# First pass of a gated convolution: eight row sums along W of each tile go from VectorE to ScalarE

## What was changed

Of each tile's 56 row sums along W, ScalarE now takes 24 rows instead of 16, GpSimd still 28 (rows 24 to 51 instead of 16 to 43), and VectorE four instead of twelve. The added rows stand in ScalarE's program in `rows(12, AROWS)`, behind the normalisation of the next tile. The scratch buffer JUNK2 grows with AROWS.

```diff
-AROWS, PROWS = 16, 28
+AROWS, PROWS = 24, 28
 TROWS = 16
 DFROM = AROWS + PROWS
```

## What the kernel has to compute

```python
# x: (64, 256, 56, 56) float32, i.e. 8 clips of T = 8 frames
def _branch(x5, w, g, b, axis):                 # x5: (B, T, C, H, W)
    y = jnp.moveaxis(x5, axis, 1)
    p = jnp.stack([y.max(axis=1), y.mean(axis=1)], axis=1)
    z = conv3d(p, w, padding=1)                 # 3x3x3, 2 channels in, 1 out
    mu = z.mean(); var = ((z - mu) ** 2).mean() # over the whole tensor
    z = (z - mu) * lax.rsqrt(var + EPS) * g + b
    return x5 * jnp.moveaxis(sigmoid(z), 1, axis)

x5 = group_norm(x, G=32).reshape(B, T, C, H, W)
out = x + 0.25 * (branch over C + branch over T + branch over H + branch over W)
```

## The kernel as it stood

| | |
|---|---|
| time, median of 3 runs | 3437.99 us (3436.13 to 3439.42) |
| profiled execution | 3434.45 us, span 3432.6 us |
| VectorE (DVE) busy | 3050.4 us, 89% |
| TensorE (PE) busy | 2755.7 us, 80% |
| ScalarE (ACT) busy | 2434.4 us, 71% |
| GpSimd (POOL) busy | 1455.1 us, 42% |

### Profiler output for the unedited kernel

The page is one execution under the profiler, slowest core; times in us unless marked ns, Lnnn a source line. Parts: engine busy times, 40 slices in busy tenths (PEclk is TensorE's granted clock), DMA queues, the critical chain, the costliest instruction groups (busy, mean ns, idle before and its releaser), DMA issues.

```text
span 3432.6 us, 46703 instructions
## 1 busy us (share of the span) xinstructions
PE 2755.7 (80%) x12388; PEld 1763.7 (51%) x12388; DVE 3050.4 (89%) x2850; ACT 2434.4 (71%) x6285; POOL 1455.1 (42%) x1271
## 2 busy tenths in 40 slices
PE   6788998998999999899899998557667566665565
PEld 5566765776676676676576675233233222222222
DVE  6999999899999899899899899229999888888888
ACT  4677677677677676686676786027888688776877
POOL 2698677676677577576676676100000000000000
PEclk8889999999999999999999999778888888888888
DMA  3256676776776675775776764668999999999998
GB/s 127 98 197 211 197 234 202 206 224 207 210 225 203 201 239 185 215 234 169 229 238 178 233 222 142 205 178 350 426 412 412 403 388 383 392 395 395 377 383 357
DMA packets 234130, 899.23 MB, mean 262 GB/s; under 512 B 80407, under 2 KB 144711, under 8 KB 178375
## 3 DMA queue, kind: packets, MB, share of 16 engines
q1 hardware_dynamic: 233079, 893.75, 74.4%
q10 hardware_dynamic: 768, 2.41, 0.2%
HBM read 575.64 MB, written 320.43 MB: 261 GB/s over the span
## 4 chain that ended last, share of the span: by engine, by line
POOL 29%; issue 23%; DMA 17%; ACT 9%; DVE 7%; PE 4%; SPq 1%; POOLq 1%; ACTq 0%; DVEq 0%
POOL S L671 10%; DMA S<-z_d 9%; DMA out<-S 6%; POOL S L684 6%; POOL S L680 5%; ACT S L854 3%; POOL S L677 3%; ACT S L829 3%; POOL S L699 2%; ACT S L879 2%; POOL S L694 2%; DVE S L1107 2%; PE PS L1262 2%; PE PS L1156 2%; DMA S<-p_d 1%
## 5 line engine op out<-in xcount | busy, mean ns | idle before, releaser
L1262 PE MATMUL PS<-S 112*128 112x448 bf16 (+1 forms) x2688 | 686.7, 413 | 400.9 <-DVE S L1107 395.4
L1156 PE MATMUL PS<-S 120*128 120x392 f32 (+3 forms) x2304 | 759.5, 482 | 93.3 <-DMA S<-p_d 93.3
L1181 PE MATMUL PS<-S 128*128 128x224 f32 x3584 | 754.4, 371 | 62.2 <-DMA S<-x 45.8
L1181 PEld LDWEIGHTS PS<-S 128*128 128x128 f32 x3584 | 710.4, 201 | 85.1 <-issue 48.7
L671 POOL TENSOR_TENSOR S<-S 128x2240 f32<-128x2240 f32 x96 | 476.2, 4961 | 511.2 <-DVE S L994 509.5
L1262 PEld LDWEIGHTS PS<-S 112*128 112x128 bf16 (+1 forms) x2688 | 276.7, 111 | 759.5 <-DVE S L1107 451.6
L1156 PEld LDWEIGHTS PS<-S 120*128 120x128 f32 x2304 | 441.5, 197 | 326.8 <-issue 321.4
L759 ACT ACTIVATE S<-S 128x56 bf16<-128x56 f32 x2048 | 484.5, 244 | 6.2 <-issue 6.2
L1112 DVE SCALAR_TENSOR_TENSOR S<-S 128x3136 f32<-128x3136 f32 x128 | 446.0, 3485 | 45.2 <-ACT S L854 41.0
L1107 DVE TENSOR_TENSOR S<-PS,S 128x1344 f32<-128x1344 f32 (+1 forms) x384 | 454.8, 1237 | 12.9 <-PE PS L1262 12.8
L1003 DVE TENSOR_REDUCE S<-S 128x28 f32<-128x1568 f32 x256 | 442.2, 1766 | 0.0
(11 more groups left out here) (113 smaller groups left out, 2837.9 us busy)
## 6 DMA issues: line engine op xcount, KB each, us to landing
S<-x SPq DMA_DIRECT2D x256, 1568.0 KB, 11.7
out<-S SPq DMA_DIRECT2D x128, 1568.0 KB, 17.5
S<-p_d SPq DMA_DIRECT2D x768, 122.5 KB
p_d<-S SPq DMA_DIRECT2D x16, 3360.0 KB, 10.5
S<-p_d SPq DMA_DIRECT2D x192, 140.0 KB
z_d<-S SPq DMA_DIRECT2D x128, 196.0 KB, 9.3
S<-z_d SPq DMA_DIRECT2D x16, 1568.0 KB, 22.4
p_d<-S SPq DMA_DIRECT2D x16, 1344.0 KB, 14.0
```

Of the source, the lines that this page charges most:

```text
L1156: last = nc.tensor.matmul(dst, band_[:, tap, :], src, start=(number == 0), stop=(number == TAPS - 1), skip_group_check=True)
L1181: ins = nc.tensor.matmul(PS[:, HSUM, 0:HB], IDN, V[:, i % SLOTS, ch * HB:(ch + 1) * HB], start=(ch == 0), stop=(ch == HW // HB - 1))
L1262: ins = nc.tensor.matmul(dst, GT[0:k, j % 2, s, :], SELR[0:k, j % ROWS, cols], start=(s == 0), stop=(s == 2))
```

## A guess before measuring

It took VectorE, TensorE and ScalarE as nearly full together in the first pass, with TensorE's 15.3 us a step limiting VectorE's gain. Terms of -38, +28 and +16 us summed to +6: 3444 us, range 3405 to 3478.

## On the chip

Change in run time: +0.65%.

The changed kernel takes 3458.0 us (median of 5 runs, 3455.49 to 3462.18), the kernel before 3437.99 us: a ratio of 1.0065, 95% interval 1.0049 to 1.0082, so 20 us slower. The profiled execution has a span of 3456.9 us against 3432.6 us. Nearly the whole difference is made in the first pass: its last L981 starts at 2162.2 us instead of 2139.8 us, and from there to the last L1107 of the second pass it takes about as long as before (1281.9 us against 1280.0 us).

What follows compares the result with a forecast made beforehand.

Steps and rivals of the forecast that it cites:

- VectorE's saving: VectorE's L1014, reduces cut from 336 to 112 elements: 0.3 to 0.4 us a tile, 38 to 51 us, counted as -38.
- the bound taken from the reduce L1009: VectorE's L1014 at 491 ns apiece, set against 341 ns for L1009's reduce of 112 elements: 0.3 us a tile saved.
- ScalarE's rows in its waits: Eight more row sums behind L800, 1.85 us a tile, 237 us in all, mostly vanishing in ScalarE's waits.
- a late L1213: TensorE's L1213 starts some 0.35 us later in about 80 steps where L776 does not wait for TensorE: +28 us.
- a later copy L814: ScalarE's copy L814 lands later; VectorE's L985 waits for it about 1 us in 16 tiles: +16 us.
- the foreseen 44 us: Cost of ScalarE's added rows: 28 us through TensorE's L1213 and 16 us through VectorE's wait for L814.
- 0.35 us of lateness a step: Assumed later start of TensorE's L1213 where L776 does not wait for TensorE, in about 80 steps: +28 us.
- the two waits on ScalarE: TensorE's later L1213, +28 us, and VectorE's L985 waiting for copy L814, +16 us, entered as separate costs.
- The strongest way to the other side: ScalarE's waits swallow the rows wholly, TensorE's waits for x shrink, VectorE's saving goes through: 3410 us.

## Looking back

### Why the direction was right and the size was not

**The main cause.** The eight added row sums of ScalarE stand behind the normalisation L800 and ahead of the next step's statistics L776, while ScalarE's largest idle time lies elsewhere, at L783. With the same 24 rows on ScalarE and eight of them moved from behind L800 into the wait at L783, the kernel took 0.9947 of the time before instead of 1.0065, 3417.7 instead of 3458.0 us. So neither the number of rows nor ScalarE's busy time (2666.8 us there, 2665.9 us in the changed kernel) is the loss; their place is. The path on which the delay travels is argued from the program and the waits: from ScalarE (L776) to TensorE (L1213, L1214), back to ScalarE (L783, L787, L800) and on to VectorE, and besides that straight to VectorE through L814 and L819. VectorE's waits for ScalarE and TensorE grew by 69 us over the first pass, against 48 us less work of its own.

**VectorE's saving: mechanism right, conversion wrong.** The prediction put VectorE's saving at 38 to 51 us and counted 38 of it as gained. L1014 fell from 491 to 261 ns, 59 us over the pass, more than the bound taken from the reduce L1009 of the same number of elements (341 ns), which writes more and reads them in steps of a row. But in a kernel where VectorE sums four rows, ScalarE still 16, and nobody the other eight, the time fell by only 19 us (ratio 0.9945). VectorE already stood 56.7 us for the normalised tile; relieved, it stood 79.2 us. Its busy time over the span fell by 46.8 us, not by 59, as other instructions of it became slower (L981 from 1812 to 1847 ns). This is the term of the sum that was mis-sized: 38 us for 19.

**ScalarE's rows in its waits: half right.** The prediction said that most of the 1.85 us a tile would vanish in ScalarE's waits, at a cost of 28 us for a late L1213 and 16 us for a later copy L814. With eight rows more on ScalarE and nothing taken from VectorE the kernel became 31 us slower by the ratio (1.0089; 25 us by the medians), so against 232 us of added busy time (2434.4 to 2666.7 us) most did vanish. Set beside the kernel with VectorE relieved alone, the rows cost 1.20 points, 41 us, so the foreseen 44 us were met. That is partly luck: the 28 us rest on 0.35 us of lateness a step that no row shows. In the changed kernel TensorE's waits for L776 at L1213 grew by 13 us in the matmul (9.4 to 22.2) and by 22 us in its weight load (18.1 to 40.3), those for L741 by 13 us, VectorE's at L814 by 38, and what these waits cost is not their sum. Whether the rows cost more once VectorE is faster (41 against 31 us) is not shown, as the difference has an uncertainty of some 15 us.

**Waits entered as costs: the step that was wrong in kind.** The sum added the two waits on ScalarE as separate terms. The wait of L985 for L814 grew by 38 us in the trace, more than twice the 16 foreseen, yet with the copy placed ahead of the rows it was gone (8.8 us) and the time did not fall (ratio 1.0072); the wait for L800 had taken its place, 68.8 to 108.4 us. The same happened with the copy L741, for which TensorE waited 21.7 us: with it made earlier, the ratio was 1.0075. Such a wait shows where the late engine is met, not what made it late. The sum came to +6 us where +20 us was measured (22 by the ratio), and nearly all of the difference is VectorE's gain. The direction was a close call, with chances of 0.47 for slower and 0.37 for faster.

**The strongest way to the other side.** The prediction named 3410 us for the case in which ScalarE's waits swallow the rows whole and VectorE's saving goes through. With the rows put into the wait the kernel took 3417.7 us, as little as with VectorE relieved and no rows added: they are swallowed whole, and a third of VectorE's 59 us goes through. In the order of the change, they come too late for it: ScalarE's wait at L783 fell only from 273.6 to 206.7 us over the pass, and to 71.1 us with the rows in it.

**What stays open.** With the rows moved in the four steps at the ends of the halves alone, the ratio was 1.0037, about a quarter of the way. The rest is made in the twelve steps between, as far as that interval tells; which of them carry most was not tried, nor how much of it goes through TensorE's waits at L1213 and how much straight to VectorE. A third path is small: the loads of x wait for the row sums of the slot that they refill (265 us before, 593 us in the changed kernel, 393 us with the rows in the wait), but TensorE waited 45.8, 48.8 and 41.7 us for x in these three.

### What to carry to other kernels

Before work is moved to the engine with the most idle time, ask where in its program the idle time lies and try the work just ahead of that wait; placed behind the normalisation and ahead of products that others wait for, the same work cost time here (ratio 1.0065) that it did not cost in the wait (0.9947). When three engines pass one tile round in a loop, neither price single waits nor add them: undoing the wait that had grown most, 38 us more than before, gained nothing. And when the fullest engine is relieved, look at what it already waits for: here 59 us of its work were worth 19.

### What was not expected of the hardware

GpSimd's program is the same but for the rows that it reads, and its busy time rose from 1455.1 to 1681.8 us. Its small L694 takes 0.38 us in many tiles, and in others as in this line of the changed kernel:

```profile
1291.92 5.36 POOL L694 TENSOR_SCALAR S<-S 128x56 f32<-128x56 f32 x1
```

VectorE's timeline over it:

```profile
1292.05 1.79 DVE L981 TENSOR_TENSOR S<-S 128x1568 f32<-128x1568 f32 x1
1293.76 3.42 DVE L985 TENSOR_TENSOR S<-S 128x3136 f32<-128x3136 f32 x1
```

The instruction lasts until both of VectorE's two-input instructions are done (1297.2 us). The median of L694 was 390 ns in the kernel before, 387 ns with eight rows more on ScalarE alone, 1104 ns in the changed kernel and 1489 ns with VectorE relieved alone (mean 2573 ns): it is slow where VectorE is relieved. The Trainium skill, GPSIMD Engine Reference, section Specifications, says that GpSimd's SBUF interfaces are shared with VectorE, with contention from VectorE instructions that have two SBUF inputs; this trace agrees, with 5.36 us beside 0.38. The slower L694 is not what made the changed kernel slow: the kernel with VectorE relieved alone has the slowest L694 and was 19 us faster, and GpSimd waited 485.0 us for VectorE at L671 in the kernel before and still 294.1 us after. Whether the overlap also lengthens VectorE's L981 (1812 to 1847 ns there) was not tried.
